# Second attention of a two-layer block: the softmax scaling moved from VectorE to ScalarE

### Which function is being tuned?

```python
q = (h @ wq + bq).reshape(b, s, H, HD).transpose(0, 2, 1, 3)     # H = 16 heads, HD = 128, s = 512
k = (h @ wk + bk).reshape(b, s, H, HD).transpose(0, 2, 1, 3)
v = (h @ wv + bv).reshape(b, s, H, HD).transpose(0, 2, 1, 3)
...
q = q * cos + _rotate_half(q) * sin
k = k * cos + _rotate_half(k) * sin
scores = jnp.einsum('bhqd,bhkd->bhqk', q, k) / math.sqrt(HD)
causal = jnp.tril(jnp.ones((s, s), bool))
scores = jnp.where(causal[None, None], scores, jnp.finfo(jnp.float32).min)
probs = jax.nn.softmax(scores.astype(jnp.float32), axis=-1).astype(q.dtype)
out = jnp.einsum('bhqk,bhkd->bhqd', probs, v)
...
return out @ wo + bo
```

### What does the change do?

The product of the probabilities of step s - 1 with the reciprocal of their row sum leaves VectorE's list and becomes a ScalarE `Copy` with a scale for each row, placed behind the exponential of step s and ahead of the copy of the turned probabilities. It works in place on the same buffer and raises the same semaphore. VectorE keeps the reciprocal.

```diff
                             act.activation(pr[s % (LAG + 1)][:, 0:w], sc[s % 2][:, 0:w], ACT.Exp, bias=nmax[:, s:s + 1],
                                            scale=1.0, accum_out=ssum[:, s:s + 1]).then_inc(sem("b_exp"), 1)
+                        if 1 <= s <= B_STEPS:
+                            act.wait_ge(sem("b_rsum"), s)
+                            p = pr[(s - 1) % (LAG + 1)][:, 0:((s - 1) % NT + 1) * P]
+                            act.activation(p, p, ACT.Copy, scale=rsum[:, s - 1:s]).then_inc(sem("b_pr"), 1)
                         if s >= LAG:
...
                         if s >= 1:
-                            w = ((s - 1) % NT + 1) * P
                             v.wait_ge(sem("b_exp"), s)
                             v.reciprocal(rsum[:, s - 1:s], ssum[:, s - 1:s]).then_inc(sem("b_rsum"), 1)
-                            v.wait_ge(sem("b_rsum"), s)
-                            p = pr[(s - 1) % (LAG + 1)][:, 0:w]
-                            v.tensor_scalar(p, p, rsum[:, s - 1:s], None, ALU.mult).then_inc(sem("b_pr"), 1)
```

### What does the profiler show before the change?

How to read it: one execution, slowest core, us unless ns; L and a number is a source line. 1 busy time by engine, 2 the same in 40 slices (tenths; PEclk the granted TensorE clock), 3 DMA queues, 4 the chain that set the end, 5 groups by cost and what they waited for, 6 DMA issues and landing times. The chain is left out here.

```text
span 512.3 us, 8015 instructions; the slowest of 8 cores (504.7 to 512.3 us)
## 1 busy us (share of the span) xinstructions
PE 446.7 (87%) x2683; PEld 321.4 (63%) x2683; DVE 352.4 (69%) x786; ACT 281.2 (55%) x690; POOL 208.5 (41%) x171
## 2 busy tenths in 40 slices
PE   3999999788889898898989899999999667778996
PEld 1555656646677676676777688669763555555454
DVE  0466676377889898988989431576867788889332
ACT  0667667412456656666664442151356999998031
POOL 1000000225677775666766200140500799997100
PEclk9989899999899999999999899987999799999999
DMA  6800000003251010120100000050059100000000
GB/s 176 235 4 1 2 1 2 1 0 107 61 184 44 20 63 22 61 63 22 42 1 2 1 2 0 0 179 2 0 168 381 68 3 0 1 1 1 1 1 10
DMA packets 15885, 24.77 MB, mean 48 GB/s; under 512 B 4415, under 2 KB 8387, under 8 KB 15588
## 3 DMA queue, kind: packets, MB, share of 16 engines
q1 hardware_dynamic: 15844, 24.25, 15.1%
HBM read 24.11 MB, written 0.13 MB: 47 GB/s over the span
## 5 line engine op out<-in xcount | busy, mean ns | idle before, releaser
L818 ACT ACTIVATE b_pr<-psum,b_nmax 128x128 f32<-128x128 f32 (+1 forms) x64 | 33.7, 526 | 53.8 <-DVE b_nmax L885 53.6
L919 POOL TENSOR_TENSOR b_qk<-b_part 128x512 f32<-128x512 f32 x32 | 43.1, 1347 | 40.4 <-DVE b_part L868 40.3
L893 DVE TENSOR_SCALAR b_pr<-b_pr,b_rsum 128x128 f32<-128x128 f32 (+1 forms) x64 | 50.4, 787 | 2.3
L868 DVE SCALAR_TENSOR_TENSOR b_part<-psum,b_bqk,b_rope 64x512 f32<-64x512 f32 x64 | 48.0, 750 | 2.1
L1355 PEld LDWEIGHTS psum<-c_diag,c_duT 128*128 128x128 f32 x256 | 31.6, 200 | 28.3 <-ACT c_diag L1476 28.2
L1355 PE MATMUL psum<-c_diag,c_duT 128*128 128x128 f32 x256 | 34.6, 290 | 16.4 <-ACT c_diag L1476 15.8
L885 DVE TENSOR_REDUCE b_nmax<-psum 128x1 f32<-128x128 f32 (+1 forms) x64 | 31.3, 491 | 24.6 <-PE psum L682 23.3
L927 POOL TENSOR_TENSOR b_qk_l<-b_qk,b_qk_h 128x512 fp32r<-128x512 f32 x32 | 41.0, 1294 | 14.3 <-ACT b_qk_h L803 14.3
L1661 POOL TENSOR_TENSOR c_dbu<-c_du,c_bs 128x512 f32<-128x512 f32 x32 | 40.4, 1284 | 5.6 <-ACT c_bs L1468 5.3
L574 POOL TENSOR_TENSOR b_wqk_l<-b_wqk,b_wqk_h 128x512 fp32r<-128x512 f32 x2 | 2.5, 1265 | 96.8 <-ACT b_wqk_h L484 96.8
L533 DVE TENSOR_REDUCE a_nmax<-psum 128x2 f32<-128x256 f32 (+3 forms) x32 | 26.3, 822 | 21.5 <-PE psum L358 21.1
(11 more groups left out here) (260 smaller groups left out, 1226.9 us busy)
## 6 DMA issues: line engine op xcount, KB each, us to landing
b_wqk<-in_b_wqk SPq DMA_DIRECT2D x16, 256.0 KB, 2.8
d_up<-in_d_wup SPq DMA_DIRECT2D x8, 512.0 KB, 10.8
b_wv<-in_b_wv SPq DMA_DIRECT2D x8, 256.0 KB, 2.7
b_wo<-in_b_wo SPq DMA_DIRECT2D x1, 2048.0 KB, 10.5
d_dn<-in_d_wdn SPq DMA_DIRECT2D x8, 256.0 KB, 10.7
a_wqkv<-in_a_wqkv SPq DMA_DIRECT2D x4, 384.0 KB, 7.8
b_rope<-in_b_rope SPq DMA_DIRECT2D x1, 1024.0 KB, 8.8
m_up<-in_m_wup SPq DMA_DIRECT2D x4, 256.0 KB, 3.5
```

Source lines behind the costliest of these rows:

```text
L818: act.activation(pr[s % (LAG + 1)][:, 0:w], sc[s % 2][:, 0:w], ACT.Exp, bias=nmax[:, s:s + 1], scale=1.0, accum_out=ssum[:, s:s + 1]).then ...
L868: ins = v.scalar_tensor_tensor(out=t[lo:lo + half_p, 1, :], in0=xb_of(h, c)[hi:hi + half_p, :], scalar=bqk[lo:lo + half_p, c, 1, h:h + 1], ...
L893: v.tensor_scalar(p, p, rsum[:, s - 1:s], None, ALU.mult).then_inc(sem("b_pr"), 1)
L919: pool.tensor_tensor(qk[c][:, :], part[c][:, 0, :], part[c][:, 1, :], ALU.add).then_inc(sem("b_qk"), 1)
```

### How long did it take before?

| | |
|---|---|
| time, median of 3 runs | 512.74 us (511.34 to 513.53) |
| the profiled execution: its time, and the span of its slowest core | 514.26 us, 512.3 us |
| busy over the whole span: TensorE, VectorE, ScalarE, GpSimd | 446.7, 352.4, 281.2, 208.5 us |

### What was expected?

The prediction took TensorE as carrying the second attention's path, with VectorE making it stop. About 10 of 17 us of TensorE idle time recovered gave 512.7 - 10 = 502.5 us, range 497 to 508 us.

### What happened to the run time?

Change in run time: -3.5%.

The kernel became faster: the ratio to the kernel before is 0.9651, 95% interval 0.9606 to 0.9695, that is 494.9 us by the 512.77 us of before. The profiled execution took 495.88 us, its slowest core 493.9 us. Some executions ran with part of the cores at a lower granted clock, so their times are left out, and what is compared beside the time is the length of the second attention, as the median over the cores of the profiled execution whose granted clock was 0.955 or more.

What follows compares the result with a forecast made beforehand.

Steps and rivals of the forecast that it cites:

- TensorE carries the path: Second attention, 150 to 250 us: TensorE, busy 91.4 of 100 us, sets the path, but VectorE makes it stop.
- the bank waits: Projections in the second attention wait 9.2 us from 150 to 300 us for rotary pieces to free their bank; all recovered.
- the 50 us of products: 64 products of 787 ns, 50.4 us, leave VectorE's list, about 0.8 us a step; not itself the gain.
- about 10 of these 17 us: TensorE's idle time, 13.0 us from 150 to 300 us plus an estimated 4 us before; about 10 us recovered.
- the short waits behind late exponentials: TensorE's short waits for late ScalarE exponentials; part of them counted as recovered, with no size of its own.
- some new waits: Deduction, not sized separately, where ScalarE's list now delays a copy that TensorE or GpSimd needs.
- ScalarE's wait for the maximum: ScalarE's exponentials wait 53.6 us in all for VectorE's row maximum; the new copy largely falls in such waiting time.
- close to full: Second attention, 150 to 250 us: VectorE busy 89.7 of 100 us, TensorE 91.4; VectorE makes TensorE stop.
- ScalarE's copy: 64 added scaling copies at about 0.44 us, 28 us in all, taking ScalarE from 63 to roughly 80% of the stretch.

### Why the prediction missed, and what made the kernel faster

**Main cause.** In the kernel before, VectorE's product (the probabilities times the reciprocal of their row sum) stood ahead of the rotary pieces in VectorE's in-order list, and it was long: 787 ns on average, up to 1.4 us. The rotary pieces free the PSUM banks of TensorE's projections, so TensorE waited 11.8 us for them. Without the product in that place the wait is 0.7 us, and the second attention takes 192.4 instead of 209.9 us (median over the cores). Of the 17.8 us between the two profiled cores, 11.1 are this wait, 2.3 other idle time of TensorE, and 4.4 time in which it counted as busy. Three runs show the two halves of the cause, place and length. Moving the product behind the rotary pieces, with VectorE's work unchanged, cut the wait to 2.8 us and the second attention to 197.7 us. A reduction of about the old lengths in the old place, added to the changed kernel, gave 204.3 and 206.4 us. A shorter one there, 29.9 us in all, gave 194.5 us: up to about 0.47 us a step (29.9 / 64) the list had nearly enough room, and what lay above that cost the time.

**Why the products were long.** They waited for GpSimd. In the trace of the kernel before, all 8 products of 512 columns that began while GpSimd was idle took 0.49 us; of the 8 that began inside a GpSimd operation, 7 found about 1.00 us of it left and took 1.28 or 1.29 us, and one found 0.52 us left and took 0.81. So each ended some 0.28 us after GpSimd had finished. Products of 256 columns fell inside such an operation 15 times of 16 and averaged 1192 ns, more than the 856 of twice the width. A form of the same product that also writes a row sum took 345 to 750 ns, by its width, and in the old place it brought the second attention down to 201.1 us. The Trainium skill (SBUF — State Buffer, Who interferes with whom) says that a plain `tensor_scalar` between SBUF buffers may enter a mode that shares a port with GpSimd and then one of the two fully blocks, while a `tensor_reduce`, and the form with an accumulator, do not. The traces agree: the plain product spread from 285 to 1439 ns without following its width, while the reduction went from 266 to 670 ns and the accumulating form from 345 to 750 ns with it.

**What was right.** The prediction said faster, that TensorE carries the path, that the bank waits are what VectorE imposes on it, and that the gain is TensorE's idle time and not the 50 us of products. TensorE's idle time in the second attention was 17.7 us before (210.60 - 192.95, on the profiled core) and 4.3 after (192.76 - 188.51); the estimate had been 17 us.

**The step that failed: "about 10 of these 17 us".** The prediction counted about 10 of TensorE's 17 idle us as recovered: the bank waits and part of the short waits behind late exponentials, less some new waits. It gave 502.5 us with a range of 497 to 508; the measured 494.9 us lies below. The second attention gave back 17.8 us on the profiled cores. The term was mis-sized in three places:
- It took off for new waits behind ScalarE's longer list. None cost time: with the scaling left out altogether, the second attention also took 192.4 us, though ScalarE was then busy for 70 of 100 us and not for 87.8. ScalarE's wait for the maximum ahead of its exponentials was 53.6 us before, and 20.9 us of it is still left.
- It read the bank waits from 150 to 300 us alone, 9.2 us, where the whole stage had 11.8; 11.1 of these went.
- Idle time was 13.4 of the 17.8 us, not 10; another 4.4 us (192.95 - 188.51) were time in which TensorE counted as busy, and for these the prediction had no term. Of those, 1.7 us lie in one place. In the kernel before, TensorE waited 2.20 us for a head's output, and the granted clock then averaged 0.66 from 284 to 288 us (0.50, the lower level of 1.2 GHz, from 284 to 286 us), so that eight output projections took 3.65 us. In the changed kernel the wait was 1.16 us, the clock from 268 to 272 us was 1.00 (2.4 GHz), and the same eight took 1.97 us. The rest was not traced to instructions.

The timelines of before, and then of after, with the busy times and granted clock behind these waits:

```profile
283.26 3.65 PE L720 MATMUL psum<-b_wo,b_attT 128*128 128x256 f32 x8 [2.20 <-ACT b_attT L796]
...
284.00:288.00 4.00, 4.00 (x17) 3.13 (x16) 0.26 (x2) 0.72 (x2) 0.04 (x1) 0.66 0.00 0
```

```profile
267.52 1.97 PE L720 MATMUL psum<-b_wo,b_attT 128*128 128x256 f32 x8 [1.16 <-ACT b_attT L796]
...
268.00:272.00 4.00, 4.00 (x22) 3.39 (x22) 0.63 (x2) 2.31 (x7) 1.06 (x1) 1.00 0.02 6
```

**A reason that was too coarse.** The prediction called VectorE close to full, 89.7 of 100 us, and named it as what makes TensorE stop. VectorE was busier still, 94.3 of 100 us, in the run with the product behind the rotary pieces, and TensorE ran 98.5 of 100. The order of the list and the length of the item ahead decided most of it, not how full the engine was.

**A size that was off without effect.** ScalarE's copy was put at 0.44 us, 28 us in all; it took 558 ns and 35.7 us. The estimate rested on copies without a scale for each row: at 512 columns such a copy took 623 ns, the scaled one 713. The Trainium skill (ScalarE: Activation LUTs, What ACT_TABLE_LOAD costs) gives about 93 ns for each per-partition operand; the trace agrees, with 90 ns.

**Open.** An extra product put back in the changed kernel brought the stage to 207.7 us and not to 209.9; its 47.9 us against 50.4 may be a part of that. The run with the long reduction lies 1.3 to 3.4 us below that one; whether those come from what the product does to GpSimd or from when the long items fall was not tried. With the product behind the rotary pieces the stage still took 5.3 us more than without it, and no run splits these. The long reduction and the accumulating form ran on other chips than the other experiments, and there the stage of the kernel before was not profiled.

### What carries over to other kernels?

An instruction that nobody needs soon can hold up one behind it in the list that frees a buffer: look at the order of the engine's list and at what the next item releases, before the busy share. Here merely moving the product behind the rotary pieces won 12.2 of the 17.5 us of the stage (209.9 - 197.7). Whether the longest items or their average set the price was not separated. When the same shape shows very different lengths in the trace, see which engine was running beside it; here a form of the instruction without such collisions won 8.7 us in the old place.

### What did the runs show of the hardware that had not been expected?

- A plain VectorE product of 512 fp32 columns, SBUF to SBUF, took 0.49 us beside an idle GpSimd and 1.28 us when it began 0.28 us into a GpSimd operation of 1.28 us; it ended 0.28 us after that one. A VectorE reduction of 512 SBUF columns averaged 668 ns in the same kind of step, and the accumulating form of the product 747 ns with no long cases.
- Reductions of 29.9 us in all on VectorE, added to the changed kernel, cost 2.1 us of the stage, and reductions of 50.3 us cost 12 to 14: the price isn't proportional.
- One wait of 2.20 us on TensorE was followed by a granted clock of 0.66 on average over 4 us (between 1.2 and 2.4 GHz, its two levels); a wait of 1.16 us at the same place was not.
